# A pre-norm decoder layer: self inputs in pairs, maxima ahead of sums, and the last inputs' products moved to VectorE

### What is the reference?

```python
def self_attention(x):            # 112 x 112 scores a head
    q, k, v = heads(x @ Wq.T + bq), heads(x @ Wk.T + bk), heads(x @ Wv.T + bv)
    s = q @ k.T / 4
    s[..., 0, -1] = s[..., -1, 0] = -1e9
    return merge(softmax(s, axis=-1) @ v) @ Wo.T

def cross_attention(x, ctx, mask):   # 112 x 375 scores a head
    e = where(mask == 0, -1e10, heads(x @ Wq + bq) @ heads(ctx @ Wk + bk).T / 4)
    a = softmax(e, axis=1)           # over the 16 heads, not over the keys
    return merge(a @ heads(ctx @ Wv + bv)) @ Wo + bo

def ffn(x):                          # fake-quantised: blocks of 16, scales in fp8, values in fp4
    h = silu(q4(x) @ q4(gate).T) * (q4(x) @ q4(up).T)      # 1024 wide
    return q4(h) @ q4(down).T

x = x + self_attention(layernorm(x))
x = x + cross_attention(layernorm(x), ctx, mask)
x = x + ffn(layernorm(x))
```

### What was edited?

1. From turn 4 on self inputs go in pairs. In an even turn PE transposes both inputs (`pair_input_T`), ACT copies both, PE makes the queries of both with 224 columns (`pair_query`) and ACT reads them in four activations (`pair_queries`); in the odd turn the keys follow into the same bank (`pair_key`, `pair_keys`), and ACT normalises the next two inputs (`both_normal`). Values stay single. Buffers `a_qz` and `a_kT` have four slots instead of three.
2. In cross turns that follow a turn with feed-forward input work (`late`: turns 5, 7 to 12, 14 and 15), DVE does `key_max(now, 0)` ahead of `head_sum(old, 2, 0)`.
3. In the last cross turn PE does `score(now, 1)` before the old batch's second chunk, half of the old third chunk goes behind `score(now, 2)`, and `gate(0, 1)`, `up(0, 1)` go ahead of the head outputs. DVE's first `hidden` goes ahead of `inverse`, and the joined block maximum and a residual go behind `hidden(0, 1)`.
4. The multiplies and products of input pairs 5 and 6 go from POOL to DVE, the rounding of these pairs moves a turn forward, and their steps stand behind `rounded`, before `clipped(0)`. Of the idle products the 10 in turns 2, 4 and 6 go, and the 3 stand in turns 3, 5 and 6.

```diff
+                    late = n > 0 and any(q is not None for q in (pair_begun(n - 1), early(n - 1, 2), early(n - 1, 3)))
-                    if old:
+                    if old and not late:
                         head_sum(old, 2, 0)
                     if now:
                         key_max(now, 0)
+                    if old and late:
+                        head_sum(old, 2, 0)
...
                 head_sum(final, 2, 1)
+                hidden(0, 0)
                 inverse(final, 2)
-                hidden(0, 0)
-                joined_block_max(0)
-                residual(in_turn(B - 2))
                 hidden(0, 1)
...
+                    if k in (1, 3):
+                        x_units_here(NPT - 2 + k // 2)
                     if k < NPT:
                         rounded(k - 1)
+                    if k in (1, 3):
+                        x_larger(NPT - 2 + k // 2)
+                    if k in (2, 4):
+                        x_clipped(NPT - 3 + k // 2)
+                        x_product_here(NPT - 3 + k // 2)
+                    if k < NPT:
+                        clipped(0)
...
+                def pair_queries(t):
+                    act.wait_ge(a_s["pair_q_ps"], pairs(t) + 1)
+                    act.wait_ge(a_s["s2_ps"], t - 2)
+                    for g in range(4):
+                        m, n = g // 2, g % 2
+                        last = act.activation(a_qz[:, t % 4:t % 4 + 2, g],
+                                              qk_ps[:, m * 2 * TOK:(m + 1) * 2 * TOK].rearrange("p (b t) -> p b t", b=2),
+                                              ACT.Identity, bias=bq_own[:, n, m:m + 1], scale=own2[:, n:n + 1])
+                    last.then_inc(a_s["pair_q"], 1)
...
+                def pair_input_T(t):
+                    pe.wait_ge(a_s["xn"], t + 2)
+                    pe.wait_ge(a_s["v"], t)
+                    for c in range(NE):
+                        for i in range(2):
+                            o = (2 * c + i) * TOK
+                            last = pe.transpose(xv_ps[:, o:o + TOK], a_xn[:, i, c * P:(c + 1) * P], identf[0:TOK, 0:TOK])
+                    last.then_inc(a_s["xnT_ps"], 2)
+
+                def pair_projected(t, m, w):
+                    for c in range(NE):
+                        last = pe.matmul(qk_ps[:, m * 2 * TOK:(m + 1) * 2 * TOK], w[:, c, m * P:(m + 1) * P],
+                                         a_xnT[:, c].rearrange("p b t -> p (b t)"), start=(c == 0), stop=(c == NE - 1))
+                    return last
...
                     score_rows(b)
+                    if first:
+                        pair_input_T(t)
+                    if other:
+                        pair_key(t - 1, 0)
...
                     a_head_outputs(b - 1)
-                    if t < B:
+                    if t < SINGLE:
                         a_input_T(t)
                     maxima_T(b)
-                    if t < B:
+                    if t < SINGLE:
                         projected(t, 0, wqT)
+                    if first:
+                        pair_query(t, 0)
+                    if other:
+                        pair_key(t - 1, 1)
                     score_columns(b)
+                    if first:
+                        pair_query(t, 1)
+                    if other:
+                        a_value(t)
                     a_project(b - 1)
-                    if t < B:
+                    if t < SINGLE:
                         projected(t, 1, wkT)
+                    if t < SINGLE or first:
                         a_value(t)
...
-                    if k in (3, 5):
+                    if k in (2, 4):
                         x_rounding(NPT - 3 + k // 2)
-                    if k in (2, 4, 6):
-                        idle_products(10, round_ps[0], gateT[:, 0, 0:512])
                     if 2 <= k <= NPT:
                         hidden_T(k - 2, 1)
-                    if k in (2, 4, 6):
+                    if k in (3, 5, 6):
                         idle_products(3, round_ps[0], gateT[:, 0, 0:512])
```

More of the change, by code:

```diff
@@ L186, in decoder_layer, with pairs @@
         LAG, WFIRST, WN = 2, 6, 6
+        SINGLE = 4
+        def pairs(t):
+            return (t - SINGLE) // 2
         one.close()
@@ L804, in scales @@
                         n = HBK + XBK
-                    if p in joined and p > 0:
-                        joined_block_max(p)
+                    if p == 0:
+                        dve.wait_ge(s["wide_read"], 3 * B)
                     dve.wait_ge(s["hidden"], 2 * p + 2)
@@ L810, in scales @@
                         rounded_second(p - 1)
+                    if p in joined:
+                        joined_block_max(p)
+                    if p == 0:
+                        residual(in_turn(B - 2))
                     if p in joined:
@@ L1166, in a_input_copy, with pair_input_copy, pair_keys, both_normal @@
                     wait(act, a_s["v_ps"], t - 1)
-                    act.copy(a_xnT[:, t % 2].rearrange("p a t -> p (a t)"), xv_ps[:, 0:NE * TOK]).then_inc(a_s["xnT"], 1)
+                    act.copy(a_xnT[:, :, t % 2, :], xv_ps[:, 0:NE * TOK].rearrange("p (a t) -> p a t", a=NE)
+                             ).then_inc(a_s["xnT"], 1)
+                def pair_input_copy(t):
+                    act.wait_ge(a_s["xnT_ps"], t + 2)
+                    act.wait_ge(a_s["v_ps"], t)
+                    act.wait_ge(a_s["qk_ps"], SINGLE)
+                    wait(act, a_s["pair_k_ps"], pairs(t))
+                    act.copy(a_xnT[:].rearrange("p a b t -> p (a b t)"), xv_ps[:, 0:NE * 2 * TOK]).then_inc(a_s["xnT"], 2)
+                def pair_queries(t):
[7 more added lines that the diff above has]
+                    last.then_inc(a_s["pair_q"], 1)
+                def pair_keys(t):
+                    act.wait_ge(a_s["pair_k_ps"], pairs(t) + 1)
+                    for m in range(NE):
+                        last = act.activation(a_kT[:, t % 4:t % 4 + 2, m],
+                                              qk_ps[:, m * 2 * TOK:(m + 1) * 2 * TOK].rearrange("p (b t) -> p b t", b=2),
+                                              ACT.Identity, bias=abk[:, m:m + 1])
+                    last.then_inc(a_s["qz"], 2)
+                def both_normal(t):
+                    a_normal(t)
+                    a_normal(t + 1)
                 def maxima_copy(b):
@@ L1216, in _ @@
                 a_normal(3)
+                a_normal(4)
                 for t in range(3, B + LAG):
                     b = t - LAG
-                    if t < B:
+                    first = SINGLE <= t < B and t % 2 == 0
+                    if t < SINGLE:
                         a_input_copy(t)
+                    if first:
+                        pair_input_copy(t)
                     if t == B:
@@ L1421, in a_value @@
                 def a_value(b):
+                    if b >= SINGLE and b % 2 == 1:
+                        pe.wait_ge(a_s["v"], b)
                     for c in range(NE):
-                        last = pe.matmul(v_ps, a_xnT[:, b % 2, c], wvT[:, c, :], start=(c == 0), stop=(c == NE - 1))
+                        last = pe.matmul(value_ps(b), a_xnT[:, c, b % 2, :], wvT[:, c, :], start=(c == 0), stop=(c == NE - 1))
                     last.then_inc(a_s["v_ps"], 1)
@@ L1722, in _ @@
                     score_rows(b)
+                    first = SINGLE <= t < B and t % 2 == 0
+                    other = SINGLE <= t < B and t % 2 == 1
+                    if first:
+                        pair_input_T(t)
+                    if other:
+                        pair_key(t - 1, 0)
                     if t == B:
@@ L1772, in _ @@
                         a_project(B - 1)
+                    if n == B - 1:
+                        score(now, 1)
                     if old:
@@ L1776, in _ @@
                         head_outputs(old, 1, 1)
-                    if now:
+                    if n < B - 1:
                         score(now, 1)
@@ L1791, in _ @@
                         head_outputs(old, 2, 0)
+                    if old and n < B - 1:
                         head_outputs(old, 2, 1)
@@ L1796, in _ @@
                         score(now, 2)
+                    if n == B - 1:
+                        head_outputs(old, 2, 1)
                     if new:
@@ L1809, in _ @@
                         up(0, 0)
+                        gate(0, 1)
+                        up(0, 1)
                     if now:
```

102 lines of the change are left out of this document (56 added, 46 removed).

### What does the profiler show before the change?

How to read it: one execution, slowest core, us unless ns; L and a number is a source line. 1 busy time by engine, 2 the same in 40 slices (tenths; PEclk the granted TensorE clock), 3 DMA queues, 4 the chain that set the end, 5 groups by cost and what they waited for, 6 DMA issues and landing times. The chain is left out here.

```text
span 573.2 us, 14885 instructions
## 1 busy us (share of the span) xinstructions
PE 532.9 (93%) x6148; PEld 384.5 (67%) x6157; DVE 503.2 (88%) x674; ACT 344.8 (60%) x601; POOL 343.8 (60%) x262
## 2 busy tenths in 40 slices
PE   7899999999899999999999999999999887989787
PEld 6777777777567777777776777777777643534444
DVE  5887888798889888898899899899899989899987
ACT  3655766767554665467565765675568454766644
POOL 3111424323318776777897979867898885666750
PEclk9999999999999999999999999999999988989997
DMA  8910000000110011101110111011100000000001
GB/s 217 314 64 1 2 3 3 2 1 2 42 40 1 11 39 48 48 6 45 48 44 4 50 48 45 6 48 48 39 11 9 9 11 8 1 19 19 20 18 56
DMA packets 16645, 20.78 MB, mean 36 GB/s; under 512 B 2821, under 2 KB 14322, under 8 KB 16578
## 3 DMA queue, kind: packets, MB, share of 16 engines
q1 hardware_dynamic: 14800, 19.18, 11.2%
q10 hardware_dynamic: 1778, 0.66, 0.6%
HBM read 16.16 MB, written 1.84 MB: 31 GB/s over the span
## 5 line engine op out<-in xcount | busy, mean ns | idle before, releaser
L427 POOL TENSOR_TENSOR work<-work,rden 125x1792 f32<-125x1792 f32 x48 | 172.5, 3593 | 3.8
L1029 ACT ACTIVATE work<-scores 125x896 f32<-125x896 f32 x96 | 88.9, 985 | 95.4 <-PE scores L1458 95.4
L717 DVE TENSOR_REDUCE negmax<-scores 125x112 bf16<-125x1792 f32 x48 | 97.2, 2025 | 18.6 <-PE scores L1448 18.1
L725 DVE TENSOR_REDUCE den<-work 125x56 f32<-125x896 f32 x96 | 102.4, 1066 | 10.1 <-ACT work L1029 10.0
L425 POOL TENSOR_TENSOR rden<-rden,stays 125x112 f32<-125x112 f32 x48 | 22.2, 462 | 64.7 <-DVE rden L730 63.9
L1448 PE MATMUL scores<-qz,kT 32*125 32x224 f32 x768 | 50.5, 377 | 2.4 <-ACT work L1029 1.7
L1458 PE MATMUL scores<-negmax,identb 125*125 125x448 bf16 x192 | 45.1, 357 | 7.8 <-DVE negmax L717 7.6
L1484 PE MATMUL head_out<-work,v 125*32 125x112 f32 x1536 | 49.2, 268 | 0.0
L1555 PE MATMUL wide<-ctxT,ck 128*128 128x375 f32 x128 | 48.6, 500 | 0.0
L630 DVE TENSOR_REDUCE a_mpad<-scores 112x8 bf16<-112x896 f32 x32 | 33.5, 1092 | 15.2 <-PE scores L1350 15.1
L1569 PE MATMUL wide<-cv,ctxT 128*125 128x256 f32 x192 | 46.7, 379 | 0.0
(11 more groups left out here) (274 smaller groups left out, 1174.3 us busy)
## 6 DMA issues: line engine op xcount, KB each, us to landing
ctx_sb<-in_ctx SPq DMA_DIRECT2D x16, 375.0 KB
mask_sb<-in_mask_Bx1xSxS_if SPq DMA_DIRECT2D x16, 164.1 KB, 5.6
xsx<-in_x SPq DMA_DIRECT2D x4, 448.0 KB, 10.1
out_x<-ores SPq DMA_DIRECT2D x6, 256.0 KB, 2.2
a_raw_w<-in_L_ffn_gate_w SPq DMA_DIRECT2D x1, 1024.0 KB, 9.0
a_raw_w<-in_L_ffn_up_w SPq DMA_DIRECT2D x1, 1024.0 KB, 11.6
a_raw_w<-in_L_ffn_down_w SPq DMA_DIRECT2D x1, 1024.0 KB, 13.6
xt<-xsx SPq DMA_DIRECT2D x4, 112.0 KB, 2.2
```

The lines of the kernel that those rows point to most:

```text
L427: pool.tensor_tensor(ex2[0:KP, kc], ex2[0:KP, kc], over, ALU.mult).then_inc(s["prob"], 1)
L717: dve.tensor_reduce(negmax[0:KP, :], scores[0:KP, :, 0:4 * TOK].rearrange("p j (h t) -> p t j h", h=4), AX.XY, ALU.max, negate=True).then_ ...
L725: link(dve.tensor_reduce(den[0:KP, kc, half], ex2[0:KP, kc, :, half, :].rearrange("p g t s -> p t g s"), AX.XY, ALU.add))
L1029: act.activation(ex2[0:KP, kc, 4 * i:4 * i + 4].rearrange("p (j m) t s -> p j m s t", m=NE), scores[0:KP, 2 * i:2 * i + 2, 0:4 * TOK].rear ...
```

### How long did it take before?

| | |
|---|---|
| median of 3 runs | 573.68 us |
| profiled execution | 574.91 us |
| its span | 573.2 us |
| PE busy | 532.9 us (93%) |
| DVE busy | 503.2 us (88%) |
| ACT, POOL busy | 344.8 us, 343.8 us (60% each) |
| mean granted PE clock | 0.982 |
| DMA | 36 GB/s mean |

### Did it help?

Change in run time: -1.3%.

The changed kernel takes **566.84 us** (median of 4 runs, 565.97 to 567.01) against 573.63 (4 runs, 573.54 to 574.16) for the kernel before: ratio 0.987, 95% interval 0.9855 to 0.9886, so 6.8 us. Forecast was 566.0. The profiled execution took 565.97 us, span 564.2, mean granted clock 0.991; the one of before 574.91, span 573.2.

What follows compares the result with a forecast made beforehand. No stage waits for memory; each is bound by a loop through several engines. Gains 3.6 + 2.3 + 0.6 + 1.2 = 7.7 us bring the profiled 574.91 to 567.2, and the median to 566.0; range 561.5 to 571.

Steps and rivals of the forecast that it cites:

- Part 1: Self turns 4 to 15: inputs in six pairs, 16.55 us a pair against 17.18; gain 3.6 us, bounds -1.9 to +5.
- Part 2: Nine cross turns: first maximum ahead of the old batch's sum; gain 2.3 us, bounds -1.4 to +3.9.
- Part 3: Last cross turn and feed-forward entry: reordering brings VectorE's work to its end at 473.4 against 473.9; gain 0.6, bounds 0 to 1.5.
- Part 4: Feed-forward: last inputs' multiplies and products on VectorE, idle products removed; gain 1.2 us, bounds 0 to 3.5.
- wait for the second input: Even self turn: TensorE, free at 1.1 us, waits 0.4 us for ScalarE's second normalised input, ready at 1.5.
- The maxima's place in VectorE's queue: Self turns after pairing: VectorE, some 8 us of work in a rounding turn, is late next, with maxima at 3.95.
- the first rival: Self pairs: ScalarE's query activations at twice the time and the second input's wait give -1.9 instead of 3.6, 571.5 us; chance 0.13.
- Turns 7 and 9 cancel: Cross turns 7 and 9: a 0.22 us gain at the maximum cancels against a 0.84 delay with 0.6 idle.
- the step that read the 0.52 as the price of the order: Feed-forward entry: `hidden(0, 1)` waited for TensorE until 470.29; with gate and up moved ahead it would end at 470.0.
- The lock on the multiply: Feed-forward tiles 1 and 3: VectorE's multiply waits for GpSimd's second division, adding 0.6 each; gain 1.2 with it, 2.4 without.
- the idle products only held TensorE: Feed-forward tiles 2, 4 and 6: without idle products the up product starts when its buffer is free, within the 12.5 us.
- The clock rival: Feed-forward: without idle products the array falls to 1.2 GHz, 7 us per whole tile; two such tiles give 580.2 us; chance 0.05.

Runs made afterwards that it cites:

- single: Changed kernel with self inputs taken one by one again in all turns; median 569.24 us, ratio 0.9907 to the kernel before.
- sums_first: Changed kernel with the old batch's sum ahead of the first maximum in every cross turn again; median 568.75 us, ratio 0.9892 to the kernel before.
- round_even: Changed kernel with feed-forward weights rounded one self turn earlier, 568.66 us; a second try also moved the global scales and the variance, 569.58 us.
- reads_112: Changed kernel with a pair's queries read by eight ScalarE activations of 112 columns instead of four of 224; median 571.02 us, ratio 0.9939 to the kernel before.
- four_turns: Changed kernel with the maximum ahead of the sum only in cross turns 5, 8, 10 and 12; median 565.95 us, ratio 0.9841 to the kernel before.
- seven_turns: Changed kernel with the maximum ahead of the sum in seven cross turns, without 11 and 15; median 565.64 us, ratio 0.9848 to the kernel before.
- mult_gpsimd: Changed kernel with the multiply of the last two inputs back on GpSimd, the product staying on VectorE; median 567.53 us, ratio 0.9873 to the kernel before.
- idle_back: Changed kernel with the ten idle products of feed-forward turns 2, 4 and 6 put back; median 569.62 us, ratio 0.9914 to the kernel before.

### Why was the prediction right?

The time was right to 0.8 us, and the sum of terms was 7.7 where the spans show 9.0 and the medians 6.8. Parts 1 and 2 were right in their mechanism, as single and sums_first show by undoing them. No run undoes part 3, and of part 4 the runs undo pieces only; that part 3's number fits is in good part luck. By its own steps:

**Part 1, 3.6 predicted, 3.4 measured.** Turns of 8.65 and 7.9 were forecast, 8.70 and 7.96 came. Inside, two terms were off against each other. A record of 224 columns costs 0.23 us (0.92 for four, 105.38 to 106.30), not 0.21, so it saves less over two of 112 columns, and on the keys, where two of 112 took 0.22, nothing. The 0.4 us wait for the second input did not come: the row scores held TensorE until 1.16 into the turn and the input was ready at 1.11. The maxima's place in VectorE's queue, forecast as what is late next, is what binds; the round_even runs show it, and the first rival's mechanism stands right behind it, as reads_112 shows.

**Part 2, 2.3 predicted, 2.5 measured** (3.0 at turn 15's maximum, less 0.5 that turn 15 loses after it). Turns 5, 8, 10 and 12 alone gain 0.53, 0.75, 0.80 and 1.02 against the steps of before, 3.1, where I read 2.8 off the waits. Turns 7 and 9 cancel as said. The losses of 11, 14 and 15 were forecast at 0.2, 0.2 and 0.1; 0.41 and, for 14 and 15 together, 0.22 were found.

**Part 3, 0.6 predicted; its own worth was not shown, and it may be nothing.** From turn 15's maximum to the first inverse the kernel before takes 30.06 us, four_turns 28.96 and the changed kernel, which loses 0.5 to turn 15's own order, 29.48. But before's stretch holds the two falls of the clock. VectorE's 1.07 us of idle time before the third maximum would not have been there at full clock: with 1.00 and 1.04 us for head outputs and scores these end at some 457.9, when VectorE is still busy. The 0.52 us before the second hidden product would not have been there either, as the gate and up products ahead of it ran some 0.9 us longer than at full clock. Without the two the stretch before is about 28.5 us (an estimate from these rows), less than the 28.96 of four_turns. So the step that read the 0.52 as the price of the order was wrong, or at least not shown: it looked at rows at 1.2 GHz. Parts 2 and 3 together: 2.9 forecast, 3.6 between the landmarks, of which 2.5 are part 2's.

**Part 4, 1.2 predicted, 1.7 between the first and the last inverse.** Both traces have two falls of the clock in this stretch, and the changed kernel's third tile would be 0.4 shorter without (13.35 us in seven_turns, where no fall lies in it, against 13.73). Tiles 2 to 6, between the ends of the last clips: 13.46, 14.87, 13.35, 12.43 and 12.42 against a forecast of 13.5, 14.7, 13.6, 12.5 and 12.5; tile 1 loses 0.07 by the inverses, not 0.2. (The times of before with which the prediction compares, 13.7 and 15.8 for tiles 2 and 3, are between the ends of the first clips; between those of the last they are 14.8 and 14.7, with the same sum.) The lock on the multiply is there, but its price was not the choice between 1.2 and 2.4 that I made of it: mult_gpsimd shows the same lock hurting VectorE's roundings when the multiply is on GpSimd, so in tile 1 it costs VectorE 0.87 us there and 1.01 when it is on GpSimd, by the starts of what follows.
The Trainium skill (SBUF — State Buffer, "Who interferes with whom") has the rule of exclusion for the whole instruction. The 0.95 at 473.94 fits it; the 0.97 of a four-element step beside GpSimd's product, which has one input, was not foreseen by my use of it.
The step that was weakest is "the idle products only held TensorE": true, but put back beside the rounding that the change moved into tiles 2 and 4 they hold it for 3.0 us (idle_back). In this order part 4 would not have paid without their removal.

**The clock rival** did not come: the feed-forward stage ran at 0.95, before at 0.93. Falls to 1.2 GHz still occur after pauses of TensorE, and the whole times follow them: of the 42 executions of the kernel before that ran beside the experiments, the nine with a mean granted clock of 0.979 took 576.4 us in the mean (575.5 to 577.0), the ten with 0.988 573.7 (572.9 to 575.2). The last tile is 0.4 us shorter in this profile, which I had not forecast: before's profile has the two first rounding products at 2.08 us, and VectorE then waits 0.32 us at 566.30, where the changed kernel's has none:
```profile
561.51 2.08 PE L1638 MATMUL wide<-work,identf 128*128 128x512 f32 x2 [0.31 <-DVE work L864]
```
Before's profiled execution had 0.982, all four of the changed kernel 0.991. The 1.6 us of the entry and the 0.4 of the last tile together are near the 2.2 us by which spans and medians disagree. That they are that difference is not shown, as only one execution of each kernel has a trace.

### What carries over to other kernels?

Where a loop goes through several engines, price the next engine in line by making it slower on purpose: 0.98 us more on ScalarE cost 0.82 a pair, which no busy share (40 of 68 us) told. A change of order in one turn is to be counted together with the next turn: gains of 0.3 came back as losses, and losses that were added one by one were one loss. Before a wait is taken for the price of an order, or two landmarks are compared, look at the granted clock of that stretch in both traces: here falls made 0.4 us in one comparison and some 1.6 in another, as much as the terms looked for. And moving an instruction off an engine with which its neighbours share memory access gains little if those neighbours only change places with it.

### What did the runs show of the hardware?

- A wider read is cheap on ScalarE: 0.35 us each for 112 columns of fp32 (eight in 2.81), 0.46 for 224 (four in 1.83).
- A VectorE instruction of 112 x 4 elements with one input took 0.97 us beside GpSimd's 1.92 us product, and ended as that did; alone 0.17. The kernels before and after have three such steps each in the self turns, of 0.38 to 1.05 us, every one ending within 0.03 us of the end of a GpSimd product.
- GpSimd's maximum over partitions shows 0.39 us in the trace, but its next instruction starts 7.5 us after it began (43.95 to 51.45), with nothing that the profile shows it waiting for; 7.2 in the changed kernel, 7.7 before. Its result was read by VectorE 0.42 us after it began (round_even, 43.76 to 44.18).
- The granted clock can fall in the first 20 us too. The same stretch in seven_turns and in the changed kernel:
```profile
18.00:20.00 2.00, 2.00 (x11) 2.00 (x11) 1.97 (x7) 0.00 (x0) 0.00 (x0) 0.50 1.10 350
```
```profile
18.00:20.00 2.00, 2.00 (x19) 1.92 (x19) 1.97 (x6) 0.46 (x2) 0.00 (x0) 1.00 1.12 356
```
  The code is the same up to there. TensorE ran at 1.2 GHz in the one and at 2.4 in the other, and the second self turn took 12.49 us instead of 10.97. Between two executions with the same code up to there this alone makes 1.5 us, more than most single edits here are worth.
